# Attention scores by key: four products of 512 columns with q masked by head, in place of sixteen of 128 with k masked

### What is the reference?

```python
q, k, v = proj(query, Wq), proj(key, Wk), proj(value, Wv)      # 16 heads of 8 channels
scores = einsum('bhqd,bhkd->bhqk', q, k) / sqrt(8)
scores = scores + attention_bias[:, None, None, :]
probs = softmax(scores, axis=-1)
out = einsum('bhqk,bhkd->bhqd', probs, v)
out = out.transpose(0, 2, 1, 3).reshape(B, SQ, 128) @ Wo.T
```

### Which lines change?

q is kept four times with a mask by head (`qm`), as k was and still is (`km`), and k and q are also kept plain (`kn`, `qn`). The scores by query still take plain q as stationary and masked k as moving operand. The scores by key take plain k as stationary and the four masked copies of q as the moving operand, so that one product per group of partitions has 512 columns, where four products of 128 columns had a masked k each. Some buffers become aliases of others to make room: the bias split is done in place in `lo`, the loaded projection weights lie in `km` of stream 0 until they are reordered at the start, and `kn` and `qn` lie in `sa` and `sbb` of the RWKV part.

```diff
@@ -81,7 +81,6 @@
             return [sb(f"{name}{s}", shape, dt) for s in range(STREAMS)]
 
         W = sb("W", [P, LAYERS * LAYER_W, P])
-        WX = sb("WX", [P, 3, P])
         WXO = sb("WXO", [P, P])
         WXH = sb("WXH", [P, 3, P])
         WE = sb("WE", [P, UNITS * 3, P])
@@ -134,13 +133,12 @@
         ctxs = per_stream("ctxs", [P, N])
         hi = per_stream("hi", [P, N], F32R)
         lo = per_stream("lo", [P, N], F32R)
-        qn = per_stream("qn", [P, N])
         km = per_stream("km", [P, 4, N])
+        qm = per_stream("qm", [P, 4, N])
 
         vz = per_stream("vz", [P, ROWS * 4, WINDOWS])
         ow = sb("ow", [P, WINDOWS])
         kbias = per_stream("kbias", [P, ROWS])
-        bsp = per_stream("bsp", [P, N], F32R)
         smax = per_stream("smax", [P, 4, 32])
 
         gt = per_stream("gt", [P, ROWS, EXPERTS])
@@ -166,7 +164,7 @@
 
         ee = den = dh
         zz = [inner(t) for t in pp]
-        bhi = lo
+        bhi = bsp = lo
         wT = [t[0:WROWS, :] for t in hi]
         xa = xn
         xT = mr
@@ -175,6 +173,9 @@
         x1 = [t[:, 2, :].rearrange("p (b t) -> p b t", b=ROWS) for t in kf]
         brow = [t[:, FF - 1, :] for t in kf]
         mT = [t[:, :].rearrange("p (g t) -> p g t", t=P) for t in hi]
+        WX = km[0][:, 0, 0:3 * P].rearrange("p (i c) -> p i c", i=3)
+        kn = [flat(t)[:, 0:N] for t in sa]
+        qn = [flat(t)[:, 0:N] for t in sbb]
         hT = [t[:, :] for t in mk]
         inv = [t[:, :] for t in mv]
 
@@ -498,12 +499,11 @@
                                              mT[s][parts, :, :].rearrange("p t q -> p (t q)"),
                                              start=True, stop=False, skip_group_check=True)
                         toks = slice(b * P, (b + 1) * P)
-                        for t in range(4):
-                            for g in range(4):
-                                part = slice(32 * g, 32 * g + 32)
-                                last = nc.tensor.matmul(ps[s][:, g, t * P:(t + 1) * P], km[s][part, t, toks],
-                                                        qn[s][part, toks], start=False, stop=t == 3,
-                                                        skip_group_check=True)
+                        for g in range(4):
+                            part = slice(32 * g, 32 * g + 32)
+                            last = nc.tensor.matmul(ps[s][:, g, :].rearrange("p (t q) -> p t q", t=4), kn[s][part, toks],
+                                                    qm[s][part, :, toks], start=False, stop=True,
+                                                    skip_group_check=True)
                         last.then_inc(sig["st_ready"][s], 1)
 
                     def weighted(s, b):
@@ -682,15 +682,17 @@
                     for s in both:
                         act.wait_ge(sig["kT"][s], 1)
                         for t in range(4):
-                            last = nc.scalar.activation(km[s][:, t, :], ps[s][:, 2, :], ACT.Identity,
+                            nc.scalar.activation(km[s][:, t, :], ps[s][:, 2, :], ACT.Identity,
                                                         scale=PLACE[:, t:t + 1])
-                        last.then_inc(sig["k_kept"][s], 1)
+                        nc.scalar.activation(kn[s], ps[s][:, 2, :], ACT.Identity).then_inc(sig["k_kept"][s], 1)
                         act.wait_ge(sig["vT"][s], 1)
                         nc.scalar.activation(vz[s][:, :, :].rearrange("p n (t r) -> p n t r", t=4)[:, :, :, 0:HEAD],
                                              ps[s][:, 3, :].rearrange("p (n t d) -> p n t d", t=4, d=HEAD),
                                              ACT.Identity).then_inc(sig["v_kept"][s], 1)
                         act.wait_ge(sig["qT"][s], 1)
-                        nc.scalar.activation(qn[s][:, :], ps[s][:, 1, :], ACT.Identity).then_inc(sig["q_kept"][s], 1)
+                        for t in range(4):
+                            nc.scalar.activation(qm[s][:, t, :], ps[s][:, 1, :], ACT.Identity, scale=PLACE[:, t:t + 1])
+                        nc.scalar.activation(qn[s], ps[s][:, 1, :], ACT.Identity).then_inc(sig["q_kept"][s], 1)
                     nc.scalar.preload_act_table_set("natural_log_exp_and_others")
                     def exponentials(s, b):
                         act.wait_ge(sig["st_ready"][s], b + 1)
```

### What does the profiler show before the change?

One profiled execution on the slowest core, in us unless ns is written; L12 is line 12 of the kernel. 1 busy time (PEld: TensorE's weight loads), 2 busy tenths in 40 slices (PEclk: granted clock), 3 DMA queues, 4 the chain that ended last, 5 costly groups with the idle time before them and its releaser, 6 DMA issues. The chain is left out here.

```text
span 1793.7 us, 21440 instructions
## 1 busy us (share of the span) xinstructions
PE 1251.3 (70%) x8064; PEld 808.1 (45%) x8064; DVE 1168.8 (65%) x3020; ACT 763.4 (43%) x1138; POOL 133.4 (7%) x140
## 2 busy tenths in 40 slices
PE   1567668889266677788926666878873667677986
PEld 0344446555144445555514434565541444455553
DVE  4888853555688884356568887435656888644656
ACT  1455543435254554343425544435333455442532
POOL 2000000010000000000010000001010000000001
PEclk9787777889677887798958877779895888777988
DMA  4000000000000000000000000000000000000000
GB/s 150 1 1 1 1 24 2 1 1 1 25 1 1 1 6 18 2 1 1 1 25 1 0 1 6 19 2 1 1 1 25 1 1 0 7 19 1 1 1 12
DMA packets 14741, 16.15 MB, mean 9 GB/s; under 512 B 2191, under 2 KB 11805, under 8 KB 14493
## 3 DMA queue, kind: packets, MB, share of 16 engines
q1 hardware_dynamic: 13564, 9.35, 1.8%
q10 hardware_dynamic: 1056, 5.24, 0.8%
HBM read 12.49 MB, written 2.10 MB: 8 GB/s over the span
## 5 line engine op out<-in xcount | busy, mean ns | idle before, releaser
L388 PE MATMUL ps<-CONST,xn 128*128 128x128 f32 x320 | 82.9, 418 | 294.3 <-DVE xn L792 181.8
L398 PE MATMUL ps<-mk,W 128*128 128x512 f32 x320 | 191.4, 735 | 59.1 <-DVE mk L807 59.1
L370 POOL TENSOR_TENSOR rstd<-veps,HALF 128x4 f32<-128x4 f32 x96 | 98.9, 1031 | 1335.8 <-DVE veps L784 1165.2
L388 PEld LDWEIGHTS ps<-CONST,xn 128*128 128x128 f32 x320 | 54.5, 208 | 314.3 <-DVE xn L792 181.5
L615 ACT ACTIVATE hp<-ps,VECS 128x512 f32<-128x512 f32 x64 | 49.7, 777 | 269.8 <-PE ps L388 269.8
L914 DVE TENSOR_REDUCE smax<-ps 128x16 f32<-128x2048 f32 x32 | 73.2, 2286 | 115.9 <-PE ps L482 115.9
L393 PE MATMUL ps<-W,kf 128*128 128x128 f32 x1024 | 127.4, 278 | 16.0 <-ACT kf L625 16.0
L398 PEld LDWEIGHTS ps<-mk,W 128*128 128x128 f32 x320 | 71.2, 236 | 146.4 <-issue 135.3
L393 PEld LDWEIGHTS ps<-W,kf 128*128 128x128 f32 x1024 | 119.0, 192 | 22.1 <-ACT kf L625 22.1
L398 PE MATMUL ps<-mr,WE 128*128 128x512 f32 x256 | 126.2, 616 | 0.0
L701 ACT ACTIVATE kf<-ps,kbias 128x2048 f32<-128x2048 f32 x32 | 62.9, 1967 | 128.5 <-PE ps L504 128.5
(11 more groups left out here) (163 smaller groups left out, 2610.8 us busy)
## 6 DMA issues: line engine op xcount, KB each, us to landing
W<-wl ACTq DMA_DIRECT2D x4, 832.0 KB, 5.5
x<-xs SPq DMA_DIRECT2D x10, 256.0 KB, 3.1
ctxs<-ctxT SPq DMA_DIRECT2D x8, 256.0 KB, 3.4
kf<-bias_rows SPq DMA_DIRECT2D x8, 256.0 KB, 2.8
out<-xn SPq DMA_DIRECT2D x8, 256.0 KB, 2.3
WE<-we ACTq DMA_DIRECT2D x1, 1536.0 KB, 8.9
ROWB<-rows SPq DMA_DIRECT2D x1, 268.0 KB, 5.3
WX<-wx ACTq DMA_DIRECT2D x1, 192.0 KB, 7.7
```

Source lines behind the costliest of these rows:

```text
L370: nc.gpsimd.tensor_tensor(rstd[s][:, :], veps[s][:, :], HALF[:, :], ALU.pow).then_inc(sig["rstd"][s], 1)
L388: last = nc.tensor.transpose(ps[s][:, bank, b * P:(b + 1) * P], src[s][:, b, :], IDENT)
L398: return nc.tensor.matmul(ps[s][:, bank, :], w, src, start=start, stop=stop)
```

### How fast was the old version?

| | |
|---|---|
| median of 3 runs | 1794.15 us (1793.97 to 1796.92) |
| profiled execution, its own time | 1795.36 us |
| its span | 1793.7 us |
| TensorE matmul busy | 1251.3 us, 70% |
| VectorE busy | 1168.8 us, 65% |
| ScalarE busy | 763.4 us, 43% |
| mean granted TensorE clock | 0.807 |

### What happened to the run time?

Run time went up by 0.86%.

The changed kernel takes 1809.84 us (median of 6 runs, 1807.59 to 1811.7) against 1794.06 us (6 runs, 1793.08 to 1796.92): ratio 1.0086, 95% interval 1.0073 to 1.0099, so 15.8 us slower. Its profiled execution spans 1808.6 us where the one before spanned 1793.7: 14.9 us.

The account below looks back on a forecast made before the run. The prediction took the attention's start as bound by the serial handover of ScalarE's k, v and q copies to TensorE; 1794.15 + 22.7 (copies) - 0.3 (products) = about 1816.5 us, range 1810 to 1824.

Parts of the forecast that it names:

- The copies' price: Start of the attention, ScalarE: five more copies, about 2.84 us per stream, all on the path; about +22.7 us over four passes.
- The products' worth: Scores by key on TensorE: same columns streamed, small loads already hidden; -0.3 us for the whole run.
- The step that failed: Stages behind TensorE's wait: ScalarE's added work moves everything behind it; sum 1794.15 + 22.7 - 0.3 us.
- The way to the other side: Scores by key and weighted sums: fewer weight loads keep TensorE's clock up, about 1789 us; faster by over 0.2%: chance 0.03.
- A claim that fell: ScalarE after the copies at the attention's start: it is idle, but the copies cannot move there; no size of its own.

### Why was the prediction right in its mechanism and missed its range?

The prediction was 1816.5 us, between 1810 and 1824; the kernel took 1809.84. It had the direction, the cause and the price of the copies right, and left out what the delay does to the clock in the stages behind.

**Main cause of the outcome.** The extra copies of k and q on ScalarE stand ahead of the point where TensorE waits for q, and the order of the work makes the whole kernel wait there. They lengthen each of the four passes by 5.59 us, 22.4 us in all. With the copies in place and the old sixteen products the kernel took 1810.83 us, within 1 us of the changed kernel's 1809.84; with the new products and the copies moved off the path it took 1795.02, where the kernel before takes 1794.15. With the copies made twice it took 1835.53.

**The copies' price: right.** The prediction priced five copies at 2.84 us per stream and 22.7 us for the run, all on the path. The trace shows 22.4. The small difference lies in the plain copies: one takes 0.48 us from its start to the next, and was priced like a masked one at 0.57. The Trainium skill, TensorEngine Tiling (Array Packing), section Performance Considerations, says that emptying PSUM may become the bottleneck once small tiles speed up TensorE, and that both ScalarE and VectorE should do it. The trace agrees in so far as emptying PSUM is what TensorE waited for: with one copy given to VectorE (0.69 us, in its idle time) and the four masked ones made later from SBUF, the wait of stream 1's first product fell from 3.57 to 0.66 us. What VectorE's copy is worth by itself was not measured.

**The products' worth: right, as far as the runs can tell.** The prediction booked -0.3 us for the shape of the products, because 32 passes of 128 columns take the same time as 8 of 512 (1.91 and 1.91 us at the 1.2 GHz level, 1.05 and 1.03 at 2.4 GHz). The run with the new products and the copies off the path differs by 0.9 us, and the interval of its ratio, 0.9997 to 1.0016, holds 1 and the booked gain alike. Although 39.2 us of busy weight loads went away, nothing was gained, as they overlapped the products. The Trainium skill, TensorEngine Tiling (Array Packing), section Tiling Modes, says that different tiles can load weights and multiply in parallel; equal times with four times the loads agree with that.

**The step that failed: the clock in the stages behind.** The sum, 1794.15 + 22.7 - 0.3, took the delay to move everything behind it unchanged, and left every stage that the change does not touch at its old length: what the delay does to the clock there stood at nothing, without a reason. In fact about 6.6 us at the medians (22.4 less 15.8) came back there, and the time fell just below the range's lower end of 1810. That it missed by 0.2 us and not by more is chance, as three of the six runs lie above 1810; the 6.6 us are not, as even the lower end of the ratio's interval leaves 4.6 us (22.4 less 17.8). In the third pass the last weighted sums took 4.50 us for the same products instead of 5.70, at a mean granted clock of 0.83 instead of 0.64, and in the feed-forward part the clock was lower at the start and higher later. Over the whole run the products of the weighted sums were busy for 126.1 us (64.1 + 62.0) instead of 130.4 (66.1 + 64.3). That the stages, starting later, met the clock's rises and falls at other points is read from the traces; no run held the clock fixed, and what sets those points was not found.

**The way to the other side: wrong cause.** The prediction's rival had the clock stay up because of fewer weight loads. The old products, with all their loads, gave back about the same (1810.83 us), and the new ones without the delay gave back nothing (1795.02 us). So what came back belongs to the delay, not to the loads. How much it gives back is not a simple function of the delay: two copies instead of five left 1798.13 us, with ten runs between 1794.19 and 1803.0, and with the copies and the old products the stage from the last exponential to the norm took 9.53 us in one pass and 10.91 in the next, at mean clocks of 0.93 and 0.81. With the copies made twice the delay was 44.9 us, and only 3.5 us came back. The Trainium skill, TensorE: Matmul & The Clock Gate, section on the HAM clock gate, says that the moment of the rise varies between runs of the same kernel; the wide spread of the runs with two copies may come from that, but they do not show it: their mean granted clocks (0.809 to 0.813) do not follow their times, and the fastest has the lowest.

**A claim that fell.** The prediction held that the copies could not be moved into ScalarE's idle time. They could: plain q is kept in SBUF anyway, and the masked copies were made from it, 5.08 us for eight, before the first exponential needed ScalarE.

### What carries over to other kernels?

Before trading many small products for few long ones, look whether the small ones' loads already run beside the products: here a group of the same columns in the long form took the same time elsewhere in the trace, and there was nothing to gain. Price what prepares the operands by the wait it stands ahead of; and make copies that are needed later behind the one that is awaited. Here a delay moved TensorE's clock levels in stages that were not touched and gave back 3.5 to 6.6 us; so widen a range by as much when the stages behind run at a mixed clock.

### What was not expected of the hardware?

A longer wait made later stages shorter: at the medians 6.6 of 22.4 us of delay came back, and 5.5 of 9.5, and stages that were shorter than before showed a higher mean granted clock (the one from the last exponential to the norm took 9.53 us at 0.93 for 10.80 at 0.82). Four masked copies of 512 columns start 0.57 us apart, and plain ones 0.48 us, though each shows 0.6 to 0.8 us in the trace: one instruction overlaps the next, so in such a chain their spacing is the price, not their duration.
